# Scores by quads in four banks of PSUM, two exponentials of two banks each, and an order of TensorE that looks ahead

## The diff under test

A quad's four blocks are now scored together, when four banks are free: pairs of neighbouring banks first, then what is left. Each run of banks gets its own exponential, as a rule two of two banks, each signalled behind its own last matmul. Bank 6 is the one for other results; they take another bank only while the scores on hand keep ScalarE occupied for at least `JOB_SLACK`. A block's slot in the ring is its number modulo 16. In the order of TensorE a job other than scores is taken only if it ends before the next scores are due (`scores_due`). All rank constants and the window of the feed-forward part (`FFN_FROM`, `FFN_TO`) have other values. The matmuls and their operands stay as they are. The diff, with the removed functions and the old body of `scores_of` left out:

```diff
@@ -44,7 +44,7 @@
 
 BANK = 512
 BANKS = 7
-UNIT, LEAST = 3, 1
+JOB_BANK, JOB_SLACK = 6, 1.77
...
-PATIENCE = {"start": 3.27, "middle": 0.66, "tail": 0.63}
-RANK = {"turns": 0.72, "between": 0.59, "post": 2.31, "final": 0.79, "local": 2.2, "local_last": 0.61,
-        "keys_soon": 1.83, "keys": 1.67, "ffn_late": 1.37, "ffn": 2.71, "downs_held": 0.81, "downs": 3, "qk": 0.22,
-        "qk_early": 1.26, "pv": 2.17, "pv_single": 3, "pv_lag": 1.99}
-SAME_MODE, SCORES_AHEAD, PV_HOLD = 0.87, 0.12, 10
-HELP_LATE, HELP_BUSY = -0.08, 0.1
+PATIENCE = {"start": 3.14, "middle": 0.11, "tail": 0.29}
+RANK = {"turns": 1.67, "between": 1.11, "post": 2.49, "final": 3, "local": 2.15, "local_last": 1.05,
+        "keys_soon": 0.49, "keys": 1.84, "ffn_late": 1.94, "ffn": 2.47, "downs_held": 1.12, "downs": 2.64,
+        "qk": 0.64, "qk_early": 2.66, "pv": 3, "pv_single": 2.98, "pv_lag": 2.6}
+SAME_MODE, SCORES_AHEAD, PV_HOLD = 1.35, 2.81, 8
+PE_LATE = 0.24
+HELP_LATE, HELP_BUSY = -0.42, 0.6
...
-FFN_FROM, FFN_TO = 152.38, 226.71
-BLOCK_PACE, KEYS_LEAD = 0.91, 76.88
+FFN_FROM, FFN_TO = 81.3, 202.93
+BLOCK_PACE, KEYS_LEAD = 1.51, 77.12
...
@@ -475,64 +476,45 @@
     def free_bank(self, t):
...
-        return min(free, key=lambda b: (min(b, BANKS - 1 - b) if b < BANKS - 1 else -1, -b)) if free else None
+        waiting = self.next_block < RG * len(self.quads) and self.scores_left(t) < JOB_SLACK
+        if JOB_BANK in free or waiting or not free:
+            return JOB_BANK if JOB_BANK in free else None
+        return max(free, key=lambda b: (b ^ 1 not in free, b))
+
+    def score_banks(self, t):
+
+        free = [b for b in range(BANKS) if self.bank_free[b] <= t]
+        if len(free) < RG:
+            return None
+        pairs = [[b, b + 1] for b in range(0, BANKS - 1, 2) if b in free and b + 1 in free][:RG // 2]
+        rest = [b for b in free if all(b not in p for p in pairs)]
+        for b in rest[:RG - 2 * len(pairs)]:
+            if len(pairs[-1:]) and pairs[-1][-1] == b - 1 and len(pairs[-1]) == 1:
+                pairs[-1].append(b)
+            else:
+                pairs.append([b])
+        return pairs
+
+    def make_units(self, runs):
+
+        quad = self.next_block // RG
+        for banks in runs:
+            u = dict(n=len(self.units), quad=quad, blocks=[self.next_block + i for i in range(len(banks))], bank=banks[0],
+                     width=self.quads[quad].width, free_after=quad - RING // RG if quad >= RING // RG else None)
+            u["before"] = [x for x in dict.fromkeys(self.bank_user[b] for b in banks) if x is not None]
+            for b, bank in zip(u["blocks"], banks):
+                self.bank_of[b] = bank
+                self.bank_user[bank], self.bank_free[bank] = ("exp", u["n"]), 1e9
+            self.next_block += len(banks)
+            self.units.append(u)
+        return quad
+
+    def qk_time(self, q):
+        t = q.width / 2400 + 0.057 * len(q.diagonal)
+        return t + q.width / 2400 + 0.23 if q.kind == "local" else t
 
...
     def pe_step(self, t):
-        n = len(self.units)
         if self.next_block == RG * len(self.quads):
             self.choose_group(t)
         found = []
-        if (self.next_block < RG * len(self.quads)
-                and (n < 2 or (len(self.exp_end) > n - 2 and self.exp_end[n - 2] <= t))
-                and self.free_run(t)[1] >= min(LEAST, RG * len(self.quads) - self.next_block)):
+        if self.next_block < RG * len(self.quads) and self.score_banks(t):
             rank = RANK["qk" if self.scores_left(t) < SCORES_AHEAD else "qk_early"]
             found.append((rank - SAME_MODE * (self.last_mode == "qk"), 0.0, "qk", None))
         if self.quads_done < len(self.quads):
...
             ready = self.pe_ready(item)
             if part == 0:
-                ready = max(ready, min(self.bank_free))
+                ready = max(ready, t if self.free_bank(t) is not None else 1e9)
             if ready <= t:
                 found.append((self.pressing(name, item, "PE") - SAME_MODE * (self.last_mode == "full"), ready, name, (item, part)))
+        due = self.scores_due(t)
+        found = [x for x in found if x[2] == "qk" or t + self.pe_time(x) <= due + PE_LATE]
         if not found:
             return False
         self.keep_busy(t)
         _, _, name, what = min(found, key=lambda x: x[:2])
         if name == "qk":
-            u = self.make_unit(t)
-            d = self.qk_time(u) + (MODE_SWITCH["qk"] if self.last_mode != "qk" else 0)
+            quad = self.make_units(self.score_banks(t))
+            d = self.qk_time(self.quads[quad]) + (MODE_SWITCH["qk"] if self.last_mode != "qk" else 0)
             self.last_mode = "qk"
-            self.order["PE"].append(("qk", n))
-            self.exp_at.append(t + d + PE_SEEN)
+            self.order["PE"].append(("qk", quad))
+            while len(self.exp_at) < len(self.units):
+                self.exp_at.append(t + d + PE_SEEN)
             self.times.append(t + d + PE_SEEN)
         elif name == "pv":
             q = self.quads[self.quads_done]
@@ -629,6 +611,23 @@
             self.order["PE"].append(("idle", n, b, self.bank_user[b]))
             self.last_mode = "full"
 
+    def pe_time(self, what):
+
+        if what[2] == "pv":
+            q = self.quads[self.quads_done]
+            return self.pv_time(q, self.part) + (MODE_SWITCH["pv"] if self.last_mode != "pv" else 0)
+        item, part = what[3]
+        return pe_parts(item)[part] + (MODE_SWITCH["full"] if self.last_mode != "full" else 0)
+
+    def scores_due(self, t):
+
+        if self.next_block == RG * len(self.quads) or not self.units:
+            return 1e9
+        q = self.quads[self.next_block // RG]
+        possible = sorted(self.bank_free)[RG - 1]
+        start = t + self.scores_left(t) - self.qk_time(q) - MODE_SWITCH["qk"] - PE_SEEN
+        return max(possible, start)
+
...
     def units_of(n):
-        return [u for u in UNITS if any(b // RG == n for b in u["blocks"])]
+        return [u for u in UNITS if u["quad"] == n]
...
                     nb, wide = len(u["blocks"]), u["width"]
-                    nc.scalar.activation(probs[:, u["slot"]:u["slot"] + nb, 0:wide],
+                    slot = u["blocks"][0] % RING
+                    nc.scalar.activation(probs[:, slot:slot + nb, 0:wide],
                                          scores[:, u["bank"]:u["bank"] + nb, 0:wide],
                                          ACT.Exp, scale=EXP_SCALE).then_inc(exp_done, 1)
...
-            def scores_of(u):
...
+            def scores_of(n):
+                q, units = QUADS[n], units_of(n)
+                for u in units:
+                    for user in u["before"]:
+                        if user[0] == "exp":
+                            pe.wait_ge(exp_done, user[1] + 1)
+                        else:
+                            for signal, count in seen.item(*user):
+                                pe.wait_ge(signal, count)
+                for signal, count in seen.item("q_turn", q.kind, q.c, q.gp):
+                    pe.wait_ge(signal, count)
+                for signal, count in seen.item("k_turn", q.kind, q.c, q.gp):
+                    pe.wait_ge(signal, count)
+                banks = [plan.bank_of[RG * n + i] for i in range(RG)]
+                rows = [slice(SLOT * i, SLOT * (i + 1)) for i in range(RG)]
+                ends = {u["blocks"][-1] % RG for u in units}
+                if q.kind == "local":
+                    for signal, count in seen.consts(6):
                         pe.wait_ge(signal, count)
+                    for i in range(RG):
+                        mine = eye[rows[i]].rearrange("p (a q) -> p a q", a=1).to_broadcast([RQ, q.width // RQ, RQ])
+                        nc.tensor.matmul(scores[:, banks[i], 0:q.width], outside[rows[i]].rearrange("p a k -> p (a k)"), mine,
+                                         start=True, stop=False, skip_group_check=True)
+                if q.diagonal:
+                    for signal, count in seen.consts(5):
                         pe.wait_ge(signal, count)
+                count = len(q.pieces[0])
                 for j in range(count):
+                    for i in range(RG):
+                        p = q.pieces[i][j]
+                        last = j + 1 == count and not q.diagonal
+                        qt = QT[q.kind][p.g][rows[i], q.c % bufs[q.kind]]
                         if q.kind == "global":
+                            mm = nc.tensor.matmul(scores[:, banks[i], p.col:p.col + p.hi - p.lo],
+                                                  KT["global"][rows[i], p.g, 0, p.k0:p.k0 + P], qt[:, p.lo:p.hi], start=j == 0,
+                                                  stop=last, skip_group_check=True)
+                        else:
+                            for half, (t, k0) in enumerate(zip(p.tiles, p.k0)):
+                                mm = nc.tensor.matmul(scores[KW * half:KW * (half + 1), banks[i], p.col:p.col + P],
```

(39 more changed lines are left out.)

## The computation

```python
def sdpa(q, k, v, mask):
    scores = jnp.einsum('bhqd,bhkd->bhqk', q, k) / np.sqrt(HD).astype(np.float32)
    scores = jnp.where(mask, scores, jnp.float32(-1e+30))
    probs = jax.nn.softmax(scores, axis=-1)
    return jnp.einsum('bhqk,bhkd->bhqd', probs, v)
...
x = x + global_latent_attn(rmsnorm(x, norm1_w), ...)   # mask: i >= j
x = x + local_gqa_attn(rmsnorm(x, norm2_w), ...)       # mask: 0 <= i - j < 32
...
h = silu(fp4_linear(x, w_gate)) * fp4_linear(x, w_up)
return fp4_linear(h, w_down)
...
xn = _layernorm(x)
return x + attention(xn) + ffn(xn)
```

## Where the time went without the edit

| | before |
|---|---|
| time, median of 3 (us) | 354.08 (353.94 to 354.94) |
| profiled execution: time, span (us) | 354.8, 352.9 |
| TensorE matmul busy (us) | 337.2 (96%) |
| VectorE busy (us) | 292.3 (83%) |
| ScalarE busy (us) | 289.0 (82%) |
| exponentials (L1167): count, busy (us) | 211, 265.5 |
| score matmuls (L1217): count, busy (us) | 640, 72.1 |
| weighted sums (L1258, global values): count, busy (us) | 2304, 143.4 |

### Profiler output for the unedited kernel

The page is one execution under the profiler, slowest core; times in us unless marked ns, Lnnn a source line. Parts: engine busy times, 40 slices in busy tenths (PEclk is TensorE's granted clock), DMA queues, the critical chain, the costliest instruction groups (busy, mean ns, idle before and its releaser), DMA issues.

```text
span 352.9 us, 10431 instructions
## 1 busy us (share of the span) xinstructions
PE 337.2 (96%) x4486; PEld 178.3 (51%) x4486; DVE 292.3 (83%) x735; ACT 289.0 (82%) x265; POOL 10.1 (3%) x34
## 2 busy tenths in 40 slices
PE   7989989999999999999999999999999999999985
PEld 3545545445454435454344344555446545569554
DVE  3999999999985987258887786889999999989974
ACT  1289898999989998999989999889967997765250
POOL 7300000000000000000000000000000000000000
PEclk9999999999999999999999999999999999999978
DMA  7200000000000000000000000000000001000012
GB/s 194 52 3 2 2 2 4 2 2 2 2 2 3 2 2 2 3 4 2 1 2 2 2 2 2 1 3 2 2 0 2 2 2 33 3 2 2 2 32 59
DMA packets 6675, 3.88 MB, mean 11 GB/s; under 512 B 1062, under 2 KB 6502, under 8 KB 6630
## 3 DMA queue, kind: packets, MB, share of 16 engines
q1 hardware_dynamic: 5766, 2.73, 2.8%
q10 hardware_dynamic: 864, 0.49, 0.5%
HBM read 2.17 MB, written 1.05 MB: 9 GB/s over the span
## 4 chain that ended last, share of the span: by engine, by line
PE 52%; DVE 21%; ACT 19%; issue 7%; POOL 0%; DVEq 0%; ACTq 0%; POOLq 0%
PE o_acc L1258 21%; ACT probs L1167 18%; PE scores L1217 8%; PE scores L1394 5%; PE scores L1324 3%; PE scores L1284 2%; PE scores L1368 2%; PE scores L1413 2%; DVE q_tmp L1468 1%; DVE q_tmp L1476 1%; DVE q_tmp L1474 1%; PE scores L1312 1%; DVE qs L1460 1%; PE scores L1222 1%; PE scores L1354 1%
## 5 line engine op out<-in xcount | busy, mean ns | idle before, releaser
L1167 ACT ACTIVATE probs<-scores 128x1536 f32<-128x1536 f32 (+2 forms) x211 | 265.5, 1379 | 23.0 <-PE scores L1217 10.2
L1258 PE MATMUL o_acc<-probs,Vg 128*32 128x256 f32 (+1 forms) x2304 | 143.4, 372 | 0.1
L1258 PEld LDWEIGHTS o_acc<-probs,Vg 128*32 128x32 f32 x2304 | 61.5, 109 | 50.9 <-issue 22.5
L1217 PE MATMUL scores<-QT_global,KT_g 32*128 32x512 f16 (+3 forms) x640 | 72.1, 351 | 5.8 <-ACT probs L1167 5.1
L1217 PEld LDWEIGHTS scores<-QT_global,KT_g 32*128 32x128 f16 x640 | 19.6, 91 | 60.2 <-ACT probs L1167 33.0
L1284 PE MATMUL scores<-ident 128*128 128x512 f16 x104 | 25.4, 395 | 1.9 <-POOL ident L1062 1.9
L1394 PE MATMUL scores<-wguT,xqT 128*128 128x352 f32 x64 | 23.4, 486 | 0.2 <-DVE h L1753 0.2
L1284 PEld LDWEIGHTS scores<-ident 128*128 128x128 f16 x104 | 10.2, 101 | 13.8 <-issue 2.3
L1618 DVE STREAM_TRANSPOSE o_sb<-o_acc 128x512 f32<-128x512 f32 x16 | 11.4, 715 | 6.6 <-PE o_acc L1258 6.3
L1233 PE MATMUL scores<-eye,causal 32*128 32x128 f16 x256 | 15.5, 214 | 0.0
L1659 DVE COPY Vl<-scores 64x256 f32<-64x256 f32 x8 | 3.4, 420 | 14.1 <-PE scores L1340 14.0
(11 more groups left out here) (190 smaller groups left out, 414.7 us busy)
## 6 DMA issues: line engine op xcount, KB each, us to landing
x_sb<-in_L_attn_hidden SPq DMA_DIRECT2D x4, 256.0 KB, 4.1
out<-x_sb SPq DMA_DIRECT2D x4, 256.0 KB, 2.3
rope_sb<-rope_tables ACTq DMA_DIRECT2D x1, 256.0 KB, 3.8
hq<-in_L_ffn_w_gate SPq DMA_DIRECT2D x1, 176.0 KB
hq<-in_L_ffn_w_up SPq DMA_DIRECT2D x1, 176.0 KB
wd_raw<-in_L_ffn_w_down SPq DMA_DIRECT2D x1, 176.0 KB, 5.3
l_wq_raw<-in_L_attn_l_wq ACTq DMA_DIRECT2D x1, 64.0 KB, 3.6
g_wq_raw<-in_L_attn_g_wq SPq DMA_DIRECT2D x1, 64.0 KB, 3.3
```

The lines of the kernel that those rows point to most:

```text
L1167: nc.scalar.activation(probs[:, u["slot"]:u["slot"] + nb, 0:wide], scores[:, u["bank"]:u["bank"] + nb, 0:wide], ACT.Exp, scale=EXP_SCALE). ...
L1217: mm = nc.tensor.matmul(scores[:, u["bank"] + i, p.col:p.col + size], KT["global"][rows, p.g, 0, p.k0:p.k0 + P], qt[:, p.lo:p.hi], start=j ...
L1258: mm = nc.tensor.matmul(o_acc[RQ * i:RQ * (i + 1), lo:hi], v, probs[:, plan.slot_of[RG * n + i], at:at + hi - lo], start=q.first and part ...
```

## On the chip

The kernel now needs 3.4% less time.

The changed kernel takes 342.55 us (median of 4 runs, 341.52 to 343.04) against 354.35 us for the kernel before beside it: a ratio of 0.9662, with a 95% interval of 0.9635 to 0.9689, or 11.8 us less.

What follows compares the result with a forecast made beforehand. TensorE and ScalarE were taken to bound the kernel together, ScalarE the middle and TensorE the end. TensorE came to 330 us, ScalarE to about 334 us; 7 us on the larger gave 341 us, range 330 to 355 us.

Steps and rivals of the forecast that it cites:

- ScalarE's bound: Whole kernel: 299 us busy on ScalarE, first exponential at 23.4 us, 12 us after the last one's start; about 334 us.
- 7 us for handing banks over: Added to the larger engine bound, because two nearly full engines must still hand banks to each other: 7 us.
- The score matmuls: Scores on TensorE: 144 sets in place of 211, at 0.34 us a set, saving 23 us.
- TensorE's sum: Whole kernel: TensorE about 314 us busy plus its 16 us unbusy before the change, 330 us.
- Two-bank exponentials: Exponentials on ScalarE: 518 ns a bank in passes of two, 501 in passes of three; 10 us more over 576 blocks.
- The moved window: Feed-forward part: its moved window puts work of the end under the middle's exponentials, so the end shrinks; no size given.
- The risk named: Scores after each quad's first pair is read: TensorE late by 0.25 us on 144 quads, 36 us of waits, about 370 us.

## Review

### Why the prediction was right

**The main cause.** The change takes matmul time off TensorE, and its new order uses that time to keep ScalarE supplied and to move work of the end under the exponentials. In the kernel before TensorE was nearly full (271.95 of 280 us between 20 and 300 us) while ScalarE was not (259.12). Scoring four row groups at once takes nearly as long as three (0.40 and 0.39 us a set), so 144 sets in place of 211 free time on TensorE. The new order fills it with the feed-forward part (its gate matmuls begin at 123 us and not at 187). ScalarE then gets its scores in time and is nearly full too (274.56 of 280), the last exponential starts 10.9 us earlier, and less is left behind it.

Four runs bear this out. With about 25 us of matmuls added to the changed kernel, at two different places of its order, it took 364.8 and 366.2 us, so its whole gain is lost. With a part of the weighted sums left out of the kernel before, 21.6 us of TensorE, and its order kept, it took only 4.6 us less (349.8 us). With the feed-forward window alone put back the changed kernel took 350.3 us, so 7.7 of the 11.8 us gained are gone. For the full gain both halves are needed, the time and an order that uses it. The figures of 4.6 and 7.7 us come from different kernels and are no split of the gain. The added and the left-out matmuls were not known to the plan of the order, so they show what a fixed order makes of the time.

**Point by point.**

- *The forecast was 341 us, from ScalarE's bound of about 334 us and 7 us for handing banks over.* Measured were 342.55 us. The mechanism held: after the change ScalarE is nearly full up to 300 us, and 29.0 us of exponentials added to the changed kernel cost 26.4 us. That the number came so close is partly luck, as shown below the list.
- *The score matmuls were to save 23 us on TensorE and leave it 314 us busy.* The saving was larger, the busy time was not so low. Score matmuls fell from 72.1 to 53.7 us (18.4), the causal masks from 15.5 to 10.3 (5.2) and the local scores with their masks from 11.9 to 6.6 (5.3): 28.9 us together. The causal masks' matmuls also alternate between row groups now, where the old code finished one block after the other, so their part need not come from fewer sets alone. But TensorE was busy 326.1 us, 12 us more than forecast, as the filler matmuls rose from 25.4 to 33.5 us, the gate and up matmuls from 23.4 to 26.7 with less overlap, and the groups lie over each other less. This is the term that was mis-sized. It did no harm only because the sum stood on ScalarE's bound: with 326 us in place of 314 TensorE's sum would have been 342 us, the larger one, and the forecast 349.
- *Two-bank exponentials were to add 10 us on ScalarE, for 299 us.* ScalarE was busy 296.1 us, 7.1 more; the exponentials account for 5.2 of that (265.5 to 270.7). The means of single instructions (501 and 518 ns a bank) overstate the difference, because neighbouring exponentials overlap: for 25.5 us in all before and 40.9 after (count times mean, less busy).
- *The moved window was to put work of the end under the middle's exponentials.* It did, and with it taken back in the changed kernel 7.7 of the 11.8 us gained are gone.
- *The risk named was that scores come late for the second pass, 0.25 us on each quad, and 370 us.* It did not come: ScalarE was idle 7.3 us ahead of exponentials, down from 23.0. It was near, though. One more score pass for each global quad, 25.2 us in all, raised that idle time to 20.7 us and the kernel to 364.8 us.

**Luck in the number.** The forecast summed ScalarE's busy time (299 us), 23.4 us ahead of the first exponential, 12 us from the start of the last one to the end, and 7 us. ScalarE is busy within those two stretches too, 7.40 and 1.74 us in the kernel before, so 9.1 us were counted twice. Without them its bound is 325 us, less than TensorE's 330, and the forecast 337. The two stretches (columns: TensorE matmul, weight load, VectorE, ScalarE, GpSimd; then clock, DMA share, GB/s):

```profile
0.00:23.40 23.40, 20.84 (x116) 10.36 (x116) 16.01 (x56) 7.40 (x10) 10.09 (x34) 1.00 0.35 94
340.70:352.90 12.20, 8.66 (x90) 6.30 (x81) 5.55 (x13) 1.74 (x4) 0.00 (x0) 0.78 0.22 66
```

The 7 us stood for ScalarE's idle time from the first exponential to the start of the last one. In the changed kernel that is 18.7 us: 4.65 us up to 300 us, and 14.05 us behind it, where few exponentials are left:

```profile
24.40:300.00 275.60, 269.43 (x3920) 131.29 (x3918) 220.63 (x587) 270.95 (x307) 0.00 (x0) 1.00 0.01 3
300.00:329.80 29.80, 27.70 (x406) 19.07 (x410) 28.63 (x78) 15.75 (x32) 0.00 (x0) 1.00 0.01 2
```

So 7 us were enough for the middle, ScalarE's idle time at the end was missing from the sum, and the time counted twice stood in for it.

**What stays open.** That the two-bank exponentials release banks early was not tried by itself, nor was the old way of scoring with ranks and a window chosen anew for it. So the shares of the fewer sets, of the smaller exponentials and of the new constants aren't known. The look ahead was taken out (406.1 us), but the ranks go with it, so its own share isn't known either. What limits the end now was not tried: in the last 40.7 us VectorE is busy 36.0 us, and TensorE 34.8, of which 8.4 are filler. The granted clock of TensorE explains little of the gain. In the profiled execution of the kernel before its mean is 0.76 in the last 13 us, part of them at the lower level (1.2 GHz), after local scores with a wait of 1.0 us among them. But executions of that kernel with a mean clock of 1.00 (the upper level, 2.4 GHz) took 354.0 us, and those with 0.99 took 354.3 to 355.0 us.

### What to carry to other kernels

When two engines are both near full, time taken off one shows only where the order can give the other more to do: here 21.6 us less on TensorE were worth 4.6 us in the old order, kept as it was, and 25 us more cost 22 to 24 in the new one. Before such a change, read busy time by stretches for each engine; look for a stretch in which the engine to be relieved is full, and for work from the end that can move into it. Small matmuls with few contraction rows should be issued with all row groups filled: here the fourth cost 3 ns in a set of 392 ns. A bound that adds an engine's busy time to the stretches ahead of and behind its main work must leave out the busy time within those stretches (9.1 us here).

### What the runs showed of the hardware that was not expected

- The wait that the trace puts ahead of weight loads is no slack of TensorE. In the changed kernel weight loads of scores wait 38.6 us for exponentials, but score matmuls only 0.3 us; and of 25 us of added matmuls only 2 to 3 us were absorbed.
- A short activation's own length is not what it costs among others. When an exponential of 192 columns was added for each quad of the changed kernel, the added ones lasted 561 ns each, and the long ones beside them went from 1049 to 1238 ns, but ScalarE's busy time rose by 29.0 us for 144 of them, 0.20 us each.
- Exponentials that wait for scores lose the overlap with their neighbours. When 25.2 us of matmuls were added to the changed kernel, the same 297 exponentials kept ScalarE busy 278.1 us in place of 270.7, though their mean fell from 1049 to 998 ns.
